# Router logits from one block of eight stationary columns instead of five passes over four

**Profile.** How to read it: one execution, slowest core, us unless ns; L and a number is a source line. 1 busy time by engine, 2 the same in 40 slices (tenths; PEclk the granted TensorE clock), 3 DMA queues, 4 the chain that set the end, 5 groups by cost and what they waited for, 6 DMA issues and landing times.

```text
span 802.6 us, 17161 instructions
## 1 busy us (share of the span) xinstructions
PE 749.5 (93%) x6580; PEld 658.5 (82%) x6580; DVE 498.8 (62%) x1499; ACT 312.5 (39%) x713; POOL 122.8 (15%) x174
## 2 busy tenths in 40 slices
PE   3449999999999999999999999999999999999998
PEld 1337799869998799878998699987998789977987
DVE  6654855677375763868456773858647783657433
ACT  2603652164423563154522554134621545235320
POOL 2230220310211120311203111302203102101000
PEclk8657999999999999999999999999999999999999
DMA  7930022100400013000311005000220004000000
GB/s 229 251 98 19 2 87 62 37 25 5 148 16 25 25 54 95 23 20 25 105 44 40 22 5 148 20 20 25 73 76 25 2 25 130 19 5 25 1 1 23
DMA packets 36652, 41.76 MB, mean 52 GB/s; under 512 B 9207, under 2 KB 33687, under 8 KB 36381
## 3 DMA queue, kind: packets, MB, share of 16 engines
q1 hardware_dynamic: 35035, 37.52, 16.2%
q0 software_dynamic: 1536, 3.15, 1.4%
HBM read 12.79 MB, written 4.27 MB: 21 GB/s over the span
## 4 chain that ended last, share of the span: by engine, by line
PE 81%; DVE 10%; issue 2%; SPq 2%; POOL 2%; DMA 1%; ACT 1%; ACTq 0%; DVEq 0%; POOLq 0%
PE ps L912 43%; PE ps L1088 19%; PE ps L965 4%; PE ps L1002 3%; PE ps L973 2%; PE ps L1016 2%; PE ps L918 2%; SPq L297 2%; PE ps L924 1%; PE ps L1023 1%; DVE stats L615 1%; PE ps L956 1%; DVE h L697 1%; DVE ctx_n L691 1%; PE ps L1033 1%
## 5 line engine op out<-in xcount | busy, mean ns | idle before, releaser
L912 PE MATMUL ps<-x2t,w_hi 128*128 128x256 f32 (+3 forms) x1200 | 291.0, 310 | 0.0
L912 PE MATMUL ps<-x2t,w_lo 128*128 128x256 f32 (+3 forms) x800 | 232.1, 303 | 0.0
L912 PEld LDWEIGHTS ps<-x2t,w_hi 128*128 128x128 f32 (+1 forms) x1200 | 201.5, 184 | 4.3 <-issue 0.5
L1088 PE MATMUL ps<-w_down,hid 128*128 128x192 f32 (+1 forms) x960 | 186.8, 336 | 10.8 <-DVE h L764 5.8
L748 DVE TENSOR_TENSOR hid<-sg,ps 128x256 f32<-128x256 f32 (+1 forms) x192 | 90.9, 473 | 138.2 <-PE ps L912 116.7
L1088 PEld LDWEIGHTS ps<-w_down,hid 128*128 128x128 f32 (+1 forms) x960 | 153.6, 187 | 19.4 <-issue 7.3
L912 PEld LDWEIGHTS ps<-x2t,w_lo 128*128 128x128 f32 (+1 forms) x800 | 147.0, 184 | 2.4 <-issue 0.2
L505 ACT ACTIVATE sg<-ps 128x256 f32<-128x256 f32 (+1 forms) x192 | 81.5, 425 | 135.9 <-PE ps L912 133.9
L664 DVE TENSOR_REDUCE mx<-ps 128x4 f32<-128x612 f32 x96 | 73.9, 785 | 9.1 <-PE ps L965 8.8
L764 DVE SCALAR_TENSOR_TENSOR h<-ps,rt,h 128x192 f32<-128x192 f32 (+1 forms) x120 | 49.9, 416 | 47.5 <-PE ps L1088 46.1
L474 ACT ACTIVATE hid<-ps 128x459 f32<-128x459 f32 x96 | 53.2, 554 | 47.4 <-PE ps L1002 37.7
(11 more groups left out here) (116 smaller groups left out, 966.8 us busy)
## 6 DMA issues: line engine op xcount, KB each, us to landing
q_stack<-qk_parts SPq DMA_DIRECT2D x48, 160.0 KB, 3.0
k_stack<-qk_parts SPq DMA_DIRECT2D x48, 160.0 KB, 3.0
q_stack<-qk_parts SPq DMA_DIRECT2D x48, 80.0 KB, 2.2
k_stack<-qk_parts SPq DMA_DIRECT2D x48, 80.0 KB, 2.0
hid<-in_w_split SPq DMA_DIRECT2D x8, 458.0 KB, 8.7
out<-h SPq DMA_DIRECT2D x8, 384.0 KB
patches<-in_patches SPq DMA_DIRECT2D x8, 300.0 KB, 2.9
w_down<-in_w_down SPq DMA_DIRECT2D x1, 1152.0 KB, 15.3
```

The source lines that it names most:

```text
L912: ins = mm(out, l, r, start=(i == 0), stop=(i == 4))
L1088: ins = mm(ps[0:n_tok(t), bank, 0:D], hid[:, CH * e + c, tok_cols(t)], w_down[:, CH * e + c], start=(c == 0), stop=(c == CH - 1))
```

**Old kernel.**

| what | value |
|---|---|
| time, median of 3 runs | 801.07 us (801.03 to 801.2) |
| the profiled execution's own time | 804.71 us |
| span of the profile | 802.6 us |
| TensorE matmul (PE) busy | 749.5 us, 93% |
| TensorE weight load (PEld) busy | 658.5 us, 82% |
| VectorE (DVE) busy | 498.8 us, 62% |
| ScalarE (ACT) busy | 312.5 us, 39% |
| PE's share of the chain that ended last | 81% |

**Task.**

```python
def ffn(x, shared_gate, shared_up, shared_down, routed_gate, routed_up, routed_down, router_w, routing_bias):
    shared_out = expert(x, shared_gate, shared_up, shared_down)
    routing_probs = sigmoid(x @ router_w + routing_bias)        # 192 x 3 weights
    scores, indices = top_k(routing_probs, 2)
    scores = scores / scores.sum(axis=-1, keepdims=True)
    combine_w = (one_hot(indices, 3) * scores[..., None]).sum(axis=-2)
    ...
    return shared_out + combined
```

**Modification.** Two new tiles: `w_route` holds, for each of the two weight blocks, the four columns of the high router weights (three experts and a column of zeros) and beside them the four of the low weights. `sum_parts` is two 4 x 4 identities, one above the other. The router multiplies `w_route` in three passes, one per block of `x2t`, into eight rows: high-weight logits and low-weight logits. ScalarE copies eight rows instead of four. The five transposes become five ordinary float32 matmuls of the eight rows with `sum_parts`, which turn them and add the two parts. ScalarE fills `w_route` once in group 0, and two more small loads fill `sum_parts`.

```diff
+        w_route = sb("w_route", [P, 2, 8], F32R)
+        sum_parts = sb("sum_parts", [8, 4])
-        logits = sb("logits", [4, T * P])
+        logits = sb("logits", [8, T * P])
...
             sp.dma_start(v_bias[:], a["bv"]).then_inc(late_loaded, 16)
+            for i in range(2):
+                sp.dma_start(sum_parts[4 * i:4 * i + 4], a["ident"][0:4, 0:4]).then_inc(sums_loaded, 16)
...
-                nc.scalar.activation(logits[:, 0:NB * TXT], ps[0:4, 6, 0:NB * TXT], ACT.Copy)
-                nc.scalar.activation(logits[:, NB * TXT:TOK], ps[0:4, 7, 0:IMGS], ACT.Copy).then_inc(r_copied.handle, 1)
+                nc.scalar.activation(logits[:, 0:NB * TXT], ps[0:8, 6, 0:NB * TXT], ACT.Copy)
+                nc.scalar.activation(logits[:, NB * TXT:TOK], ps[0:8, 7, 0:IMGS], ACT.Copy).then_inc(r_copied.handle, 1)
...
                 img_values(g)
+                if first:
+                    act.wait_ge(w_split, 2)
+                    nc.scalar.activation(w_route[:, :, 0:4], w_hi[:, :, C_R:C_R + 4].bitcast(F32), ACT.Copy
+                                         ).then_inc(route_high, 1)
+                    nc.scalar.activation(w_route[:, :, 4:8], w_lo[:, :, C_R:C_R + 4].bitcast(F32), ACT.Copy
+                                         ).then_inc(route_low, 1)
...
                 for bank, c in ((6, slice(0, NB * TXT)), (7, slice(NB * TXT, TOK))):
-                    ins = split_mm(ps[0:4, bank, 0:c.stop - c.start], slice(C_R, C_R + 4), lambda k: x2t[:, k, c], False)
+                    for i, (wk, xk) in enumerate(((0, 0), (0, 2), (1, 1))):
+                        ins = mm(ps[0:8, bank, 0:c.stop - c.start], w_route[:, wk], x2t[:, xk, c], start=(i == 0), stop=(i == 2))
                 ins.then_inc(r_mm.handle, 1)
...
                 for t in range(T):
-                    ins = nc.tensor.transpose(ps[:, 6, 4 * t:4 * t + 4], logits[:, P * t:P * (t + 1)], ident[0:4, 0:4])
+                    ins = mm(ps[:, 6, 4 * t:4 * t + 4], logits[:, P * t:P * (t + 1)], sum_parts[:], start=True, stop=True)
```

More of the change, by code:

```diff
@@ L142, in build @@
         w_loaded = [sem(f"w_loaded{i}") for i in range(8)]
+        route_high, route_low = sem("route_high"), sem("route_low")
         w_high, w_split = sem("w_high"), sem("w_split")
-        small_loaded, late_loaded, down_loaded = sem("small_loaded"), sem("late_loaded"), sem("down_loaded")
+        small_loaded, late_loaded, down_loaded, sums_loaded = sem("small_loaded"), sem("late_loaded"), sem("down_loaded"), sem("sums_loaded")
         clear_done, consts_ready, eps_ready, pos_ready = sem("clear_done"), sem("consts_ready"), sem("eps_ready"), sem("pos_ready")
@@ L1054, in router @@
                     qk_sub.wait(pe, g + 1)
+                if g == 0:
+                    pe.wait_ge(route_high, 1)
+                    pe.wait_ge(route_low, 1)
                 for bank, c in ((6, slice(0, NB * TXT)), (7, slice(NB * TXT, TOK))):
-                    ins = split_mm(ps[0:4, bank, 0:c.stop - c.start], slice(C_R, C_R + 4), lambda k: x2t[:, k, c], False)
+                    for i, (wk, xk) in enumerate(((0, 0), (0, 2), (1, 1))):
+                        ins = mm(ps[0:8, bank, 0:c.stop - c.start], w_route[:, wk], x2t[:, xk, c], start=(i == 0), stop=(i == 2))
                 ins.then_inc(r_mm.handle, 1)
@@ L1061, in turn_logits @@
                 pass_waits(pe)
+                if g == 0:
+                    pe.wait_ge(sums_loaded, 32)
                 for t in range(T):
-                    ins = nc.tensor.transpose(ps[:, 6, 4 * t:4 * t + 4], logits[:, P * t:P * (t + 1)], ident[0:4, 0:4])
+                    ins = mm(ps[:, 6, 4 * t:4 * t + 4], logits[:, P * t:P * (t + 1)], sum_parts[:], start=True, stop=True)
                 ins.then_inc(r_turned.handle, 1)
```

**Predicted.** The prediction took TensorE to bound the kernel where the change acts: 0.66 us lost less 0.56 saved a group, some 0.8 us over eight groups, plus 0 to 0.5 us in group 0, gave 802.2 us, range 800.0 to 803.4.

**After the run.** The edit hardly moved the run time (+0.33%).

The kernel with the change takes 803.51 us against 800.98 us before (medians of 22 runs each): a ratio of 1.0033, 95% interval 1.002 to 1.0045, so 0.33% slower, some 2.6 us (1.6 to 3.6).

What follows compares the result with a forecast made beforehand.

Steps and rivals of the forecast that it cites:

- TensorE bounds the stretch, so both parts count in full: From the router over the logits' turn to the next group, waits run through matmuls alone, so pass costs count in full.
- two fewer passes of each width save 0.56 us a group: Router: two fewer 512-column passes at 0.234 us and two fewer 100-column passes at 0.046 save 0.56 us a group.
- loads, not the four streamed columns, set the turn's pace: Logits' turn: the ten float32 instructions stream only four columns, so their weight loads, 191 ns each, should set the pace.
- ten loads at 0.106 us, the pace of five dense passes of the value projection, make 1.06 us, 0.66 more than now: Logits' turn: ten loads at the pace of group 7's value passes take about 1.06 us against 0.40 for five transposes.
- The sum of 0.10 us a group, most likely within 0.2%: Turn's loss less router's saving, 0.66 - 0.56 us a group, some 0.8 us over eight groups; chance within 0.2%: 0.53.
- The prediction's second pace, 0.12 us: Logits' turn: an alternative slower pace for the ten loads, at which the kernel loses 1.9 us; no chance of its own.
- filling the new tiles in group 0 costs 0 to 0.5 us: Group 0: two router weight copies and two small loads, with sync queue some 8 us to spare, cost 0 to 0.5 us.
- The way to the other side, loads as quick as a transpose's: Turn: ten loads at 0.08 us add only 0.40 us a group, giving about 799.8 us; chance over 0.2% faster: 0.13.

**Why the prediction failed.**

The measured time is 803.51 us, 0.33% above the kernel before. **The main cause: the logits' turn, as ordinary float32 matmuls, takes 1.20 us of the chain in each of eight groups where five transposes took 0.40, because it makes ten weight loads of 128 columns instead of five, at 0.112 us a step instead of 0.063. That is 0.80 us lost a group against 0.55 saved by the router's three passes, and TensorE is what the chain waits for in that stretch.** With the turn put back to transposes of the high-weight rows (the low-weight part left out), and all else of the change kept, the kernel took 796.48 us; with the turn alone changed in the old kernel it took 807.46 us, against 800.91 for the old kernel.

- *That TensorE bounds the stretch, so both parts count in full: right.* The chain there holds nothing but matmuls, before and after, and both halves of the change showed in the time: 4.4 us gained with the three passes, 6.55 lost with the turn, where the rows give 8 x 0.55 = 4.4 and 8 x 0.80 = 6.4.
- *That two fewer passes of each width save 0.56 us a group: right.* From the start of its first pass to the start of the next gate-and-up pass the router took 1.39 to 1.40 us and now takes 0.84, 0.55 to 0.56 saved.
- *That loads, not the four streamed columns, set the turn's pace: borne out.* With the stationary block cut from 128 columns to 32 (96 tokens of each 128 left out), the same ten instructions, with the same four streamed columns, took 0.40 us instead of 1.20, and the kernel 797.84 us. That it is the load of these columns and not the matmul over them was not tested apart. The Trainium skill, "TensorE: Matmul & The Clock Gate", section "LDWEIGHTS (loading the stationary operand)", says that a load's time goes by its columns and not by its rows; the trace agrees, with 186 ns for four rows, for eight, and 188 for the full 128 of the gate-and-up passes in float32r.
- *That ten loads at 0.106 us, the pace of five dense passes of the value projection, make 1.06 us, 0.66 more than now: the step that failed.* The term was mis-sized at 0.66; it measured 0.80. The pace was 0.112 us instead of 0.106, and a bare pace times ten was held against a time that has its edge in it: the old 0.40 us are 5 x 0.063 = 0.32 and 0.08 more around the loads. The new turn has the same edge: 10 x 0.112 = 1.12 and 0.08. The rows of before held both. The 0.106 is a piece of the chain divided by five, and the starts of the same passes lie 0.11 us apart (start us, us, instruction):

```profile
710.75 0.27 PE L912 MATMUL ps<-w_lo,x1t 128*128 128x192 f32 x1
710.86 0.28 PE L912 MATMUL ps<-w_hi,x1t 128*128 128x192 f32 x1
710.97 0.27 PE L912 MATMUL ps<-w_lo,x1t 128*128 128x192 f32 x1
```

  Ten steps of 0.11 us and the edge of 0.08 make 1.18.
- *The sum of 0.10 us a group, most likely within 0.2%: too small, by that term.* The turn and the router give 0.80 - 0.55 = 0.25, and the gate-and-up passes ahead of the router ran 0.04 longer, for a cause that stays open: 0.29 us a group, 2.3 us in all. The mechanism was right. The prediction's second pace, 0.12 us, gives the turn the 1.20 us that it took, and a loss of 1.9 us. The measured time lies 0.1 us past the end of the range, 803.4, which is less than its own interval (802.6 to 804.6): a difference this small needed terms good to 0.05 us.
- *That filling the new tiles in group 0 costs 0 to 0.5 us: not contradicted.* With these copies and loads in and the turn undone, the kernel was 4.4 us faster than before, all that the router saves; the interval of some 1.3 us either way is too wide to tell 0 from 0.5.
- *The way to the other side, loads as quick as a transpose's: it did not come.* An ordinary load of 128 columns lasts 186 ns with four rows or eight, a transpose's 136. Why a transpose's is quicker no run here shows.

**What to carry to other kernels.**

Adding two parts in a turn is not free because the turn is there already: as an ordinary float32 matmul each block of 128 columns is loaded twice and more slowly, and with four streamed columns behind them the loads set the pace here. Count loads and their columns before counting passes saved. Where a net is the difference of two terms of like size, read both from one start to the next, edges included: read so, the router's term was good to 0.01 us, and the turn's would have been good to 0.02.

**What the runs showed that was not expected.**

The clock of TensorE at the end varied between profiled executions: after a wait of 1.9 us, the closing 108 down matmuls took 19.51 us in two of them (the kernel before and the turn alone, with the granted clock at 0.65 to 0.78 in stretches of 3 us, between the levels of 1.2 and 2.4 GHz) and 17.83 us in the three others at 1.00. All three with the lower time have the router in three passes, but the times point to the execution and not to the kernel. The two executions with the fallen clock took 804.71 and 810.05 us, 3.6 and 2.6 us above the medians of their own kernels (801.07 and 807.46). The three others took 804.28, 795.95 and 798.04 us, within 0.8 of theirs (803.51, 796.48 and 797.84). What makes the clock fall in one execution and not in the next no run here shows. One profiled span is therefore no measure of a change of 2 us in this kernel.
